# A decoder layer on eight cores: half of the second attention's values computed in the opening from unsplit data

## The chip, the cores and the metric

The kernel runs on the 8 cores of one Trainium2 chip. Each core has one of eight batches and all the weights; the cores don't talk to each other. The metric is the device time of one execution in microseconds, on the slowest core.

## The reference, cut to what matters

```python
x = x + attn(layernorm(x), Wq, Wk, Wv, Wo)             # causal, rotary; 32 query heads, 8 key heads of 32
x = x + xattn(layernorm(x), ctx, ctx, Wq, bq, Wk, bk, Wv, bv, Wo, bo)
x = x + ffn(layernorm(x), weight, weight_scale)        # activations quantised to fp8 by blocks of 128
# in xattn:
K = key @ Wk + bk
V = value @ Wv + bv        # key = value = ctx: (256, 1024) @ (1024, 256) on each core
```

x and ctx are (8, 256, 1024) in fp32. The second attention's keys and values come from ctx alone and depend on nothing computed before.

## The kernel before, in words

**Numbers in two parts.** A product in full precision is made of three fp32r matmuls on operands that were split: high is the operand rounded to fp32r, low is what remains. `product` (L844) issues high x high, low x high, high x low. The weights arrive as 512 KB chunks of 128 x 1024 (`CHUNK_NAMES`: K0.0, K0.1, Q0.0, V0.0, Q0.1, V0.1, Q0.2, ...; the digit after the letter is the attention). A chunk lands raw in one of 11 places of a ring, ScalarE writes its high part (`split_hi`, about 1.06 us) and GpSimd its low part (`split_lo`, 2.4 us), both in the order of the chunks. The raw chunk lies under the low part.

**Loads.** SP issues them in one order: the four quarters of x, K0.0, K0.1, the rotary tables, Q0.0 and so on. `load_up_to` waits where a ring place is still held. The context comes in two halves after O0.3, and GpSimd's `split_context` splits it in one go.

**The opening.** TensorE does 84 warm-up matmuls (`warm_up`, L865, bf16 128 x 128), waits for the normalised x, transposes it, transposes the ten bias rows, does 16 more warm-ups and waits until ScalarE (`transposed_high`) and VectorE (`transposed_low`) have drained the four banks of x. Then come the keys K0.0 and K0.1 (`project`, eight steps of three matmuls of 256 columns each), and after them the timeline of attention 0, which starts with Q0.0. Q0.0 uses bank 4, where K0.0 was. K0.0's bank is drained by `tile_rotate` (VectorE), `tile_high` (ScalarE, L520) and `tile_low` (VectorE, L673). ScalarE's program at this place is:

```python
for c in range(K_CHUNKS, HI_FIRST):       # Q0.0, V0.0, Q0.1, V0.1
    split_hi(act, scalar_copy, c)
for i in range(K_CHUNKS):
    tile_high(f"K0.{i}")
```

**Between the attentions.** TensorE ends the output projection O0, whose second half (rows 128 to 255) VectorE adds, normalises (`normalise`, L644) and hands back as the second tile of h. Meanwhile TensorE computes K1.0 and K1.1 and the first two of eight steps of V1.0, all from the context. Then it transposes the second tile of h (`transpose_in("h", 1)`, at `H1_AT`), does the other six steps of V1.0, waits for all four banks of h and begins the timeline of attention 1 with Q1.0. In slots 0 and 3 of that timeline `copied_keys` spreads K1.0 and K1.1 over banks 0 to 3, which are the banks of h's second tile (0 and 1), K1.0 (2) and K1.1 (3). V1.1, the other half of the values' contraction, is done in slots 15, 16 and 23, and in slot 25 VectorE adds the bias bv while it copies the values out (`values`, L689).

**Timelines.** `timeline(attn)` exists on TensorE, ScalarE and VectorE with the same slots; each of eight units is eight slots of projection, with its maxima, scores and products some slots behind. `HI_SLOTS` says in which slots ScalarE splits a chunk.

Of the kernel before, what the change touches and what calls it, by code (L numbers as in the profile page):

```python
# [12 lines left out]
FP32 = mybir.dt.float32  # L13
# [29 lines left out]
               + [f"K1.{i}" for i in range(K_CHUNKS)] + ["V1.0", "Q1.0", "Q1.1", "V1.1"]  # L43
               + [f"Q1.{i}" for i in range(2, UNITS)] + [f"O1.{i}" for i in range(O_CHUNKS)]
               + [f"F.{i}" for i in range(O_CHUNKS)])
CHUNK = {name: c for c, name in enumerate(CHUNK_NAMES)}
CHUNKS = len(CHUNK_NAMES)
# [5 lines left out]
assert sorted(LOAD_ORDER) == sorted(HI_ORDER) == sorted(CHUNK_NAMES)  # L53
# [5 lines left out]
for _name in CHUNK_NAMES:  # L59
# [11 lines left out]
HI_AT = [dict(zip(HI_SLOTS[0], HI_ORDER[HI_FIRST:CHUNK["V1.0"]])),  # L71
# [11 lines left out]
            + [("rows", 4), ("K0.0", 4), ("K0.1", 5), ("V0.0", 6), ("V0.1", 7)]  # L83
# [45 lines left out]
CONST_DMAS = 3  # L129
# [5 lines left out]
H0_AT, H1_AT = 5, 2  # L135
SECOND_HALF_AT = [0, 2]

WARM_UP = {"before x": 84, "x": 16, "before y": 0, "y": 16}
# [19 lines left out]
def decoder_layer(nc, x, ctx, chunks, bq2, bk2, bv2, bo2, wf_scale, cos_t, sin_t, out):  # L158
    stack = ExitStack()
    with stack:  # L160
# [15 lines left out]
        for n in ("hi", "lo"):  # L176
            c_raw.append(before_rounding(f"c_raw_{n}", [P, 2, D]))
            ct.append(sb(f"ct_{n}", [P, KT, T], FP32R))
        on = [sb(f"on_{n}", [P, UNITS, T], FP32R) for n in ("hi", "lo")]
# [28 lines left out]
        bv_sb = sb("bv_sb", [P, KV], FP32)  # L208
        bias_rows = sb("bias_rows", [BIAS_ROWS, P], FP32)
# [52 lines left out]
        ctx_in = sem("ctx_in")  # L262
# [104 lines left out]
        @block.sync  # L367
        def _(sp):
            loaded = [0]

            def load_up_to(c):
                while loaded[0] <= min(c, CHUNKS - 1):
                    n = CHUNK[LOAD_ORDER[loaded[0]]]
                    held = CHUNK_NAMES[BEFORE[n][-1]] if BEFORE[n] else "-"
                    if held[0] in "QK" or (held[0] == "V" and held[3:] == "1"):

                        wait_full(sp, held)
                    elif held[0] == "V":

                        sp.wait_ge(chunk_begun, CHUNK[f"V{held[1]}.1"] + 1)  # L380
                    elif BEFORE[n]:

                        sp.wait_ge(chunk_begun, BEFORE[n][-1] + 2)
                    elif PLACE[n][0] == "C":

                        wait_full(sp, "V1.1")
                    elif PLACE[n][0] == "H":

                        wait_full(sp, f"Q1.{UNITS - 1}")
                    elif PLACE[n][0] == "K":  # L390
# [3 lines left out]
                    loaded[0] += 1  # L394

            for tt in range(TT):
# [10 lines left out]
            for dst, src in ((bv_sb[:, :], bv2.unsqueeze(0).to_broadcast([P, KV])),  # L407
                             (ws_sb[:, :], wf_scale.rearrange("n k -> (n k)").unsqueeze(0).to_broadcast([P, KT * KT])),
                             (bo_sb[:, :], bo2.unsqueeze(0).to_broadcast([P, D]))):
                sp.dma_start(dst, src, allow_slow_non_contiguous=True).then_inc(const_in, 16)  # L410
            load_up_to(CHUNKS - 1)

        @block.gpsimd
        def _(pool):
# [84 lines left out]
        def _(act):  # L499
# [68 lines left out]
            for c in range(K_CHUNKS):  # L568
                split_hi(act, scalar_copy, c)
# [7 lines left out]
            for c in range(K_CHUNKS, HI_FIRST):  # L577
                split_hi(act, scalar_copy, c)
# [4 lines left out]
            split_hi(act, scalar_copy, CHUNK["V1.0"])  # L583
            for half in range(2):
                transposed_high("h", 0, half, ht)
            split_hi(act, scalar_copy, CHUNK["Q1.0"])
            rsqrt_guess(NORM["h"] + 1)
            tile_high("K1.0")
            split_hi(act, scalar_copy, CHUNK["Q1.1"])
            tile_high("K1.1")  # L590
            for half in range(2):
                transposed_high("h", 1, half, ht)
            split_hi(act, scalar_copy, CHUNK["V1.1"])
# [15 lines left out]
        def _(dve):  # L609
# [79 lines left out]
            def values(attn, tt):  # L689
# [149 lines left out]
        def _(pe):  # L839
# [57 lines left out]
            def project_values(attn, n, of_t):  # L897
# [4 lines left out]
                dst = take_bank(use) if k == 0 else bank(use)  # L902
                high, last = product(dst[:, 0:KV], [h[:, k, tt * P:(tt + 1) * P] for h in of_t],
                                     [h[:, kk, :] for h in w], k == 0, k == KT - 1)
                if n % KT == 0:
                    begin(name, high)
                if k == KT - 1:
                    last.then_inc(acc_full[BANK[use]], 1)
# [161 lines left out]
            for tt in range(TT):  # L1070
# [3 lines left out]
              .then_inc(acc_full[BANK["rows"]], 1)  # L1074
            warm_up("x")
# [85 lines left out]
```

## Time and profile before

| | us |
|---|---|
| median of three executions | 252.08 (251.09 to 252.23) |
| the profiled execution | 251.03 |
| its span, slowest core (5) | 249.2 |
| spans of all cores | 248.5 to 249.2 |
| TensorE busy | 233.9 (94%) |
| GpSimd busy | 150.8 (61%) |
| VectorE busy | 144.0 (58%) |
| ScalarE busy | 113.5 (46%) |
| loaded from memory | 28.2 MB |

The span goes from a core's first instruction to its last; the execution's time is that of the slowest core and what lies around it. Busy shares are means over stages of different kinds. Durations in the rows are those of the profiled execution. Names such as acc<-ht_hi,w_hi give the tile written and the tiles read; heads stands for banks 0 to 3 and acc for 4 to 7. Matmuls overlap, so their starts and not their durations give the pace.

### The profile page before, as it was taken

The numbers are of one execution on the slowest core, as the hardware profiler recorded it, in microseconds if no ns is written. First come the engines' busy times: TensorE is split into PE (matmuls) and PEld (weight loads), VectorE is DVE, ScalarE is ACT, GpSimd is POOL, SyncE is SP. The second block draws the span as 40 slices with busy tenths as digits, with TensorE's granted clock in tenths as the row PEclk, the third lists the DMA queues.
The fourth block names the chain that finished last, engine by engine and source line by source line (L and its number), as shares of the span: only waits on it lengthen the run. The fifth ranks groups of instructions, "written<-read, shape, count | busy, mean of one in ns | idle before, by whom it ended". The sixth has DMA issues, their size and how long they took to land.

```text
span 249.2 us, 6130 instructions; the slowest of 8 cores (248.5 to 249.2 us)
## 1 busy us (share of the span) xinstructions
PE 233.9 (94%) x2597; PEld 195.4 (78%) x2597; DVE 144.0 (58%) x291; ACT 113.5 (46%) x180; POOL 150.8 (61%) x82
## 2 busy tenths in 40 slices
PE   1979999999999989999999999999999999989994
PEld 1969988888889767678999887778876767868783
DVE  3635655568676772373734466675675237999332
ACT  2284532544766544505259536777665752010000
POOL 5099673157699733005269999888997995050500
PEclk9999999999999999999999999999999999999999
DMA  6999809851122200019960459122216020000022
GB/s 143 294 330 337 292 4 249 266 187 46 45 87 84 87 4 3 0 40 272 330 203 3 137 193 281 70 84 88 84 20 239 7 80 0 3 0 0 0 87 84
DMA packets 9119, 29.66 MB, mean 119 GB/s; under 512 B 1146, under 2 KB 1540, under 8 KB 9092
## 3 DMA queue, kind: packets, MB, share of 16 engines
q1 hardware_dynamic: 8496, 28.22, 36.4%
q10 hardware_dynamic: 596, 1.05, 1.1%
q8 instruction: 21, 0.34, 0.5%
q14 instruction: 6, 0.05, 0.1%
HBM read 28.22 MB, written 1.05 MB: 117 GB/s over the span
## 4 chain that ended last, share of the span: by engine, by line
PE 78%; DVE 11%; DMA 4%; issue 2%; ACT 2%; POOL 1%; SPq 1%; DVEq 0%
PE acc L846 14%; PE acc L847 12%; PE acc L848 12%; PE acc L1022 11%; PE heads L962 6%; PE heads L1007 6%; DMA w_raw<-in_chunks 4%; PE heads L848 3%; PE heads L846 3%; PE heads L847 3%; DVE mx L773 3%; PE heads L936 1%; PE heads L997 1%; PE acc L976 1%; PE heads L967 1%
## 5 line engine op out<-in xcount | busy, mean ns | idle before, releaser
L363 POOL TENSOR_TENSOR w_lo<-w_raw,w_hi 128x1024 fp32r<-128x1024 f32 x43 | 102.1, 2397 | 61.9 <-ACT w_hi L503 55.0
L503 ACT ACTIVATE w_hi<-w_raw 128x1024 fp32r<-128x1024 f32 x43 | 44.5, 1058 | 5.9 <-POOL w_raw L453 2.7
L846 PE MATMUL acc<-ht_hi,w_hi 128*128 128x256 f32 x144 | 43.3, 301 | 1.6 <-DVE ht_lo L661 1.6
L773 DVE TENSOR_REDUCE mx<-heads 128x4 fp32r<-128x1024 f32 (+1 forms) x32 | 33.5, 1088 | 15.7 <-PE heads L962 9.2
L847 PE MATMUL acc<-ht_hi,w_lo 128*128 128x256 f32 x144 | 40.6, 282 | 0.0
L848 PE MATMUL acc<-ht_lo,w_hi 128*128 128x256 f32 x144 | 40.6, 282 | 0.0
L846 PEld LDWEIGHTS acc<-ht_hi,w_hi 128*128 128x128 f32 x144 | 27.4, 190 | 6.1 <-issue 5.0
L847 PEld LDWEIGHTS acc<-ht_hi,w_lo 128*128 128x128 f32 x144 | 27.5, 191 | 0.2
L848 PEld LDWEIGHTS acc<-ht_lo,w_hi 128*128 128x128 f32 x144 | 27.5, 191 | 0.0
L543 ACT ACTIVATE probs_a<-heads 128x1024 f32<-128x1024 f32 (+1 forms) x16 | 13.8, 915 | 17.9 <-PE heads L1013 13.0
L543 ACT ACTIVATE probs_b<-heads 128x1024 f32<-128x1024 f32 (+1 forms) x16 | 13.8, 916 | 11.1 <-PE heads L1013 7.6
L846 PE MATMUL acc<-w_hi,on_hi 128*128 128x512 f32 x41 | 17.3, 422 | 0.3 <-DVE on_lo L792 0.3
L962 PE MATMUL heads<-keys,part 32*128 32x256 f32 (+1 forms) x384 | 15.5, 290 | 1.1 <-issue 0.8
L847 PE MATMUL acc<-w_hi,on_lo 128*128 128x512 f32 x41 | 16.1, 392 | 0.0
L848 PE MATMUL acc<-w_lo,on_hi 128*128 128x512 f32 x41 | 16.0, 391 | 0.0
L1007 PE MATMUL heads<-part,keys 32*128 32x256 f32 (+1 forms) x384 | 15.6, 283 | 0.0
L962 PEld LDWEIGHTS heads<-keys,part 32*128 32x128 f32 x384 | 12.6, 184 | 3.6 <-issue 2.9
L792 DVE TENSOR_TENSOR on_lo<-acc,on_hi 128x256 fp32r<-128x256 f32 x16 | 6.7, 422 | 14.8 <-ACT on_hi L560 14.8
L868 PE MATMUL acc<-identb 128*128 128x128 bf16 x132 | 10.2, 250 | 5.4 <-POOL ones_r L434 5.4
L1007 PEld LDWEIGHTS heads<-part,keys 32*128 32x128 f32 x384 | 13.7, 185 | 1.1
L868 PEld LDWEIGHTS acc<-identb 128*128 128x128 bf16 x132 | 9.7, 115 | 5.4 <-POOL ones_r L434 5.4
L846 PE MATMUL heads<-w_hi,on_hi 128*128 128x512 f32 x35 | 13.7, 393 | 0.0
(213 smaller groups left out, 487.0 us busy)
## 6 DMA issues: line engine op xcount, KB each, us to landing
w_raw<-in_chunks SPq DMA_DIRECT2D x43, 512.0 KB, 6.1
xres<-in_x SPq DMA_DIRECT2D x4, 256.0 KB, 4.7
c_raw_lo<-in_ctx SPq DMA_DIRECT2D x2, 512.0 KB, 8.9
out_x<-xres ACTq DMA_DIRECT2D x4, 256.0 KB, 2.4
bo_sb<-in_bo SPq DMA_DIRECT2D x1, 512.0 KB, 7.7
c_raw_hi<-in_chunks SPq DMA_DIRECT2D x1, 512.0 KB, 7.7
c_raw_lo<-in_chunks SPq DMA_DIRECT2D x1, 512.0 KB, 8.5
h_raw_hi<-in_chunks SPq DMA_DIRECT2D x1, 512.0 KB, 6.6
```

What stands on the lines that cost most here:

```text
L363: tensor_tensor(lo, raw_place(c), hi.bitcast(FP32), ALU.subtract).then_inc(lo_split[PLACE[c]], 1)
L503: return nc.scalar.activation(dst, src, ACT.Copy)
L543: nc.scalar.activation(probs[n % 2][:, kt, :, q0:S], by_block_of_heads[:, :, kt, q0:S], ACT.Exp, scale=SCALE).then_inc(exp_done, 1)
L773: nc.vector.reduce_max(mx[n % 2][:, qt, :].rearrange("p (g d) -> p g d", d=HD)[:, :, 0], by_block_of_heads[:, :, qt, 0:nk], AX.X).then_inc ...
L792: nc.vector.tensor_tensor(on[1][:, u, :], obank[n % 2], on[0][:, u, :].bitcast(FP32), ALU.subtract).then_inc(on_lo, 1)
L846: high = nc.tensor.matmul(dst, left[0], right[0], start=first, stop=False)
L847: nc.tensor.matmul(dst, left[1], right[0], start=False, stop=False)
L848: return high, nc.tensor.matmul(dst, left[0], right[1], start=False, stop=last)
L868: nc.tensor.matmul(acc[WARM_BANK][:, 0:P], identb[:, :], identb[:, :], start=True, stop=True)
L962: last = nc.tensor.matmul(by_block_of_heads[:, g, qt, 0:nk], q[rows, a, qt * P:(qt + 1) * P], keys[rows, u, b, 0:nk], start=i == 0 and not ...
L1007: last = nc.tensor.matmul(by_block_of_heads[:, g, kt, q0:S], left, right, start=causal and i == 0 and kt == 0, stop=(i == 3 and kt == 1) i ...
L1022: last = nc.tensor.matmul(dst[HD * g:HD * (g + 1), q0:S], left(kt), probs[n % 2][:, kt, g, q0:S], start=kt == 0, stop=kt == 1, tile_positi ...
```

## The change

Of the second attention's values, the first half of the contraction (chunk V1.0 with the context's first half) is computed in the opening, between the transpose of the bias rows and the wait for x's banks. It takes the place of the 16 warm-ups. The operands are the raw fp32 context and the raw fp32 weights, in eight fp32 matmuls, and not 24 fp32r matmuls on split parts. VectorE adds bv to the two sums and keeps them in `v1_half`; in slot 25 it adds `v1_half` and not bv. V1.0 leaves the ring and gets a tile of its own, which lies under `on`.

The first half of the context, V1.0 and bv are loaded early: the context's half and V1.0 between K0.0 and K0.1, bv after the rotary tables. ScalarE splits K0.1 after x and the bias rows, no longer before. Between the attentions V1.0's steps are gone: h's second tile is transposed before step 6 of K1.1, Q1.0 waits for h's banks in two halves, and K1.1 is taken out by ScalarE and VectorE after h's second tile.

```diff
-               + [f"K1.{i}" for i in range(K_CHUNKS)] + ["V1.0", "Q1.0", "Q1.1", "V1.1"]
+               + [f"K1.{i}" for i in range(K_CHUNKS)] + ["Q1.0", "Q1.1", "V1.1"]
...
-H0_AT, H1_AT = 5, 2
+H0_AT, H1_AT = 5, 6
-WARM_UP = {"before x": 84, "x": 16, "before y": 0, "y": 16}
+WARM_UP = {"before x": 84, "x": 0, "before y": 0, "y": 16}
...
+            load_up_to(CHUNK["K0.0"])
+            load_context(0)
+            sp.dma_start(v1_raw[:, :], chunks[CHUNK["V1.0"]]).then_inc(v1_in, 16)
             load_up_to(CHUNK["K0.1"])
             for dst, src in ((cos_sb, cos_t), (sin_sb, sin_t)):
                 sp.dma_start(dst[:, :], src).then_inc(rope_in, 16)
+            sp.dma_start(bv_sb[:, :], bv2.unsqueeze(0).to_broadcast([P, KV]), allow_slow_non_contiguous=True).then_inc(bv_in, 16)
             load_up_to(CTX_AFTER)
-            for i in range(2):
-                sp.dma_start(c_raw[1][:, i, :], ctx[:, i, :]).then_inc(ctx_in, 16)
+            load_context(1)
...
             def split_context():
-                pool.wait_ge(ctx_in, 32)
+                for i in range(2):
+                    pool.wait_ge(ctx_in[i], 16)
+                    wait_full(pool, f"early{i}")
...
-            for c in range(K_CHUNKS):
-                split_hi(act, scalar_copy, c)
+            split_hi(act, scalar_copy, CHUNK["K0.0"])
...
-            for c in range(K_CHUNKS, HI_FIRST):
+            for c in range(CHUNK["K0.1"], HI_FIRST):
                 split_hi(act, scalar_copy, c)
...
-                    dve.wait_ge(const_in, CONST_DMAS * 16)
-                    copied = nc.vector.tensor_tensor(v_sb[:, tt, :], bank(use)[:, 0:KV], bv_sb[:, :], ALU.add)
+                    dve.wait_ge(v1_begun, TT)
+                    copied = nc.vector.tensor_tensor(v_sb[:, tt, :], bank(use)[:, 0:KV], v1_half[:, tt, :], ALU.add)
...
+            dve.wait_ge(bv_in, 16)
+            for tt in range(TT):
+                use = f"early{tt}"
+                wait_full(dve, use)
+                nc.vector.tensor_tensor(v1_half[:, tt, :], bank(use)[:, 0:KV], bv_sb[:, :], ALU.add).then_inc(v1_begun, 1)
+                dve.wait_ge(v1_begun, tt + 1)
+                dve.sem_inc(acc_out[BANK[use]], 1)
             dve.wait_ge(rope_in, 32)
...
-            for i in range(K_CHUNKS):
-                tile_low(f"K1.{i}")
+            tile_low("K1.0")
             for half in range(2):
                 transposed_low("h", 1, half, ht)
+            tile_low("K1.1")
...
+                if name == "Q1.0" and k % (KT // 2) == 0:
+                    for tt in range(TT):
+                        wait_drained(pe, f"h{2 * tt + k // (KT // 2)}")
...
+            def early_values():
+
+                pe.wait_ge(ctx_in[0], 16)
+                pe.wait_ge(v1_in, 16)
+                for tt in range(TT):
+                    use = f"early{tt}"
+                    dst = take_bank(use)
+                    for k in range(KT // 2):
+                        last = nc.tensor.matmul(dst[:, 0:KV], kt_view(c_raw[1][:, 0, :], T)[:, k, tt * P:(tt + 1) * P],
+                                                kt_view(v1_raw[:, :], KV)[:, k, :], start=k == 0, stop=k == KT // 2 - 1)
                     last.then_inc(acc_full[BANK[use]], 1)
...
+            early_values()
             warm_up("x")
...
             for i in range(K_CHUNKS):
                 for k in range(KT):
+                    if i == K_CHUNKS - 1 and k == H1_AT:
+                        transpose_in("h", 1)
                     project(f"K1.{i}", k, ct)
-            for n in range(KT):
-                if n == H1_AT:
-                    transpose_in("h", 1)
-                project_values(1, n, ct)
-            for i in range(2 * TT):
-                wait_drained(pe, f"h{i}")
             timeline(1)
```

ScalarE's order between the attentions moves likewise: V1.1's split stands before h's second tile and `tile_high("K1.1")` after it.

## Rows read from the trace of the kernel before

**Rows 1.** The page: busy us and share of each engine; the slices' DMA share in tenths.
```profile
PE 233.9 (94%) x2597; PEld 195.4 (78%) x2597; DVE 144.0 (58%) x291; ACT 113.5 (46%) x180; POOL 150.8 (61%) x82
...
DMA  6999809851122200019960459122216020000022
```
**Rows 2.** The waits of TensorE, core 5: total us, times, longest.
```profile
PE acc L846 <- DVE ht_lo L661: 1.6, 1, 1.6
```
**Rows 3.** Spans of two cores: us, mean granted clock.
```profile
core 2: 248.8 us, clock 0.998
...
core 5: 249.2 us, clock 0.999
```
**Rows 4.** TensorE in order of time, core 5, opening: start, us, what, idle before.
```profile
14.24 1.07 PE L868 MATMUL acc<-identb 128*128 128x128 bf16 x16
16.90 0.36 PE L846 MATMUL acc<-ht_hi,w_hi 128*128 128x256 f32 x1 [1.59 <-DVE ht_lo L661]
...
22.92 0.36 PE L846 MATMUL acc<-ht_hi,w_hi 128*128 128x256 f32 x1
```
**Rows 5.** TensorE in order of time, core 2, opening.
```profile
14.03 1.07 PE L868 MATMUL acc<-identb 128*128 128x128 bf16 x16
16.14 0.36 PE L846 MATMUL acc<-ht_hi,w_hi 128*128 128x256 f32 x1 [1.05 <-DVE ht_lo L661]
...
22.54 0.36 PE L846 MATMUL acc<-ht_hi,w_hi 128*128 128x256 f32 x1 [0.42 <-DVEq L687]
```
**Rows 6.** The chain that ended last, core 2, opening: start, us, what.
```profile
7.63 12.90 DMA w_raw<-in_chunks
...
20.55 1.06 ACT w_hi L503
...
21.91 0.43 DVE part L680
...
22.40 0.14 issue
```
**Rows 7.** ScalarE in order of time, core 2, opening.
```profile
11.48 1.06 ACT L503 ACTIVATE w_hi<-w_raw 128x1024 fp32r<-128x1024 f32 x1 [0.19 <-DMA w_raw<-in_chunks]
...
14.93 2.05 ACT L503 ACTIVATE w_hi<-w_raw 128x1024 fp32r<-128x1024 f32 x2
19.30 1.06 ACT L503 ACTIVATE w_hi<-w_raw 128x1024 fp32r<-128x1024 f32 x1 [2.32 <-DMA w_raw<-in_chunks]
```
**Rows 8.** Stretches of core 2: busy us per engine, granted clock, DMA share, GB/s.
```profile
7.63:20.55 12.92, 11.71 (x135) 11.23 (x134) 7.49 (x19) 7.67 (x13) 7.83 (x4) 1.00 1.01 330
```
**Rows 9.** The chain that ended last, core 5: one unit's second product.
```profile
198.10 1.86 PE acc L1022 x32
```
**Rows 10.** TensorE in order of time, core 5, between the attentions.
```profile
119.79 0.28 PE L846 MATMUL heads<-ct_hi,w_hi 128*128 128x256 f32 x1
...
126.27 1.04 PE L875 MATMUL heads<-ident,xn 128*128 128x128 f32 x8
...
129.29 0.28 PE L846 MATMUL acc<-ht_hi,w_hi 128*128 128x256 f32 x1
...
129.65 1.09 PE L936 MATMUL heads<-part,pick 128*128 128x512 f32 x4
```
**Rows 11.** VectorE in order of time, core 5, the same stretch.
```profile
123.54 0.82 DVE L654 TENSOR_SCALAR xn<-xres,mv,rstd 128x1024 f32<-128x1024 f32 x1
...
126.30 0.48 DVE L684 SCALAR_TENSOR_TENSOR part<-heads,bias_sb,part 128x256 fp32r<-128x256 f32 x1 [1.55 <-ACT part L529]
127.53 1.29 DVE L661 TENSOR_TENSOR ht_lo<-heads,ht_hi 128x512 fp32r<-128x512 f32 x2 [0.74 <-ACT ht_hi L516]
```
**Rows 12.** ScalarE in order of time, core 5, the same stretch.
```profile
126.90 1.09 ACT L516 ACTIVATE ht_hi<-heads 128x512 fp32r<-128x512 f32 x2 [0.63 <-PE heads L875]
```
**Rows 13.** Stretches of core 2, TensorE alone: busy us and records, clock.
```profile
7.00:8.00 1.00, 1.00 (x12) 1.00 0.96 356
...
9.00:9.50 0.50, 0.50 (x13) 1.00 0.79 262
```

More of the change, by code:

```diff
@@ L42 @@
                + [f"Q0.{i}" for i in range(2, UNITS)] + [f"O0.{i}" for i in range(O_CHUNKS)]
-               + [f"K1.{i}" for i in range(K_CHUNKS)] + ["V1.0", "Q1.0", "Q1.1", "V1.1"]
+               + [f"K1.{i}" for i in range(K_CHUNKS)] + ["Q1.0", "Q1.1", "V1.1"]
                + [f"Q1.{i}" for i in range(2, UNITS)] + [f"O1.{i}" for i in range(O_CHUNKS)]
                + [f"F.{i}" for i in range(O_CHUNKS)])
+CHUNKS = len(CHUNK_NAMES)
+CHUNK_NAMES.append("V1.0")
 CHUNK = {name: c for c, name in enumerate(CHUNK_NAMES)}
-CHUNKS = len(CHUNK_NAMES)
 LOAD_ORDER = (CHUNK_NAMES[:CHUNK["O1.6"]] + ["F.0", "F.1", "O1.6", "O1.7", "F.4", "F.5", "F.6", "F.2", "F.3", "F.7"])
@@ L52 @@
 F_ORDER = [int(name[2:]) for name in HI_ORDER if name[0] == "F"]
-assert sorted(LOAD_ORDER) == sorted(HI_ORDER) == sorted(CHUNK_NAMES)
+assert sorted(LOAD_ORDER) == sorted(HI_ORDER) == sorted(CHUNK_NAMES[:CHUNKS])
 RING = 11
@@ L58 @@
 PLACE, _ring = [], 0
-for _name in CHUNK_NAMES:
+for _name in CHUNK_NAMES[:CHUNKS]:
     if _name[0] == "F" and int(_name[2:]) in F_PLACE:
@@ L70 @@
             (3, 5, 11, 13, 19, 21, 23, 27, 29, 35, 37, 43, 45, 51, 53, 59, 61, 67, 69, 75, 77)]
-HI_AT = [dict(zip(HI_SLOTS[0], HI_ORDER[HI_FIRST:CHUNK["V1.0"]])),
+HI_AT = [dict(zip(HI_SLOTS[0], HI_ORDER[HI_FIRST:CHUNK["Q1.0"]])),
          dict(zip(HI_SLOTS[1], HI_ORDER[CHUNK["Q1.2"]:CHUNKS - 1]))]
@@ L82 @@
 USE_BANK = ([(f"x{i}", i) for i in range(2 * TT)]
-            + [("rows", 4), ("K0.0", 4), ("K0.1", 5), ("V0.0", 6), ("V0.1", 7)]
+            + [("rows", 4), ("early0", 6), ("early1", 7), ("K0.0", 4), ("K0.1", 5), ("V0.0", 6), ("V0.1", 7)]
             + [(f"K0.{i} {g}", g) for i in range(K_CHUNKS) for g in range(G)]
@@ L128 @@
 VALUES_AT = 25
-CONST_DMAS = 3
+CONST_DMAS = 2
 CONSTS = 12
@@ L178, in decoder_layer @@
             ct.append(sb(f"ct_{n}", [P, KT, T], FP32R))
+        v1_raw = before_rounding("v1_raw", [P, D])
         on = [sb(f"on_{n}", [P, UNITS, T], FP32R) for n in ("hi", "lo")]
@@ L208, in decoder_layer @@
         bv_sb = sb("bv_sb", [P, KV], FP32)
+        v1_half = sb("v1_half", [P, TT, KV], FP32)
         bias_rows = sb("bias_rows", [BIAS_ROWS, P], FP32)
@@ L261, in decoder_layer @@
         x_in = [sem(f"x_in{i}") for i in range(2 * TT)]
-        ctx_in = sem("ctx_in")
+        ctx_in = [sem(f"ctx_in{i}") for i in range(2)]
+        v1_in = sem("v1_in")
+        bv_in = sem("bv_in")
+        v1_begun = sem("v1_begun")
         raw_in = {p: sem(f"raw_in_{p}") for p in PLACES}
@@ L394, in load_up_to, with load_context @@
                     loaded[0] += 1
+            def load_context(i):
+                sp.dma_start(c_raw[1][:, i, :], ctx[:, i, :]).then_inc(ctx_in[i], 16)
             for tt in range(TT):
@@ L402, in _ @@
                 sp.dma_start(dst[:, :], src).then_inc(rope_in, 16)
+            sp.dma_start(bv_sb[:, :], bv2.unsqueeze(0).to_broadcast([P, KV]), allow_slow_non_contiguous=True).then_inc(bv_in, 16)
             load_up_to(CTX_AFTER)
-            for i in range(2):
-                sp.dma_start(c_raw[1][:, i, :], ctx[:, i, :]).then_inc(ctx_in, 16)
+            load_context(1)
             load_up_to(CONST_AFTER)
-            for dst, src in ((bv_sb[:, :], bv2.unsqueeze(0).to_broadcast([P, KV])),
-                             (ws_sb[:, :], wf_scale.rearrange("n k -> (n k)").unsqueeze(0).to_broadcast([P, KT * KT])),
+            for dst, src in ((ws_sb[:, :], wf_scale.rearrange("n k -> (n k)").unsqueeze(0).to_broadcast([P, KT * KT])),
                              (bo_sb[:, :], bo2.unsqueeze(0).to_broadcast([P, D]))):
@@ L582, in _ @@
             rsqrt_guess(NORM["h"])
-            split_hi(act, scalar_copy, CHUNK["V1.0"])
+            split_hi(act, scalar_copy, CHUNK["Q1.0"])
             for half in range(2):
                 transposed_high("h", 0, half, ht)
-            split_hi(act, scalar_copy, CHUNK["Q1.0"])
+            split_hi(act, scalar_copy, CHUNK["Q1.1"])
             rsqrt_guess(NORM["h"] + 1)
             tile_high("K1.0")
-            split_hi(act, scalar_copy, CHUNK["Q1.1"])
-            tile_high("K1.1")
+            split_hi(act, scalar_copy, CHUNK["V1.1"])
             for half in range(2):
                 transposed_high("h", 1, half, ht)
-            split_hi(act, scalar_copy, CHUNK["V1.1"])
+            tile_high("K1.1")
             timeline(1)
@@ L901, in project_values @@
                 w = weights(name, KV) if n % KT == 0 else [kt_view(h, KV) for h in place(CHUNK[name])]
-                dst = take_bank(use) if k == 0 else bank(use)
+                first = 0 if attn == 0 else KT // 2
+                dst = take_bank(use) if k == first else bank(use)
                 high, last = product(dst[:, 0:KV], [h[:, k, tt * P:(tt + 1) * P] for h in of_t],
-                                     [h[:, kk, :] for h in w], k == 0, k == KT - 1)
+                                     [h[:, kk, :] for h in w], k == first, k == KT - 1)
                 if n % KT == 0:
@@ L907, in project_values @@
                 if k == KT - 1:
+                    last.then_inc(acc_full[BANK[use]], 1)
+            def early_values():
[7 more added lines that the diff above has]
+                                                kt_view(v1_raw[:, :], KV)[:, k, :], start=k == 0, stop=k == KT // 2 - 1)
                     last.then_inc(acc_full[BANK[use]], 1)
```

## The prediction, made before the changed kernel was run

> **What bounds the kernel now.** I read the page first: TensorE is busy for 233.9 of 249.2 us, far ahead of every other engine [rows 1]. Then its waits: after its warm-up it hardly waits; the one long wait is 1.6 us for the last rounded half of the transposed x, in the opening [rows 2]. So before its last stage the kernel is a queue of TensorE work, and a microsecond added to or taken from that queue should reach the end. I checked that over cores. Core 5 starts Q0.0 at 22.92 and spans 249.2; core 2 starts it at 22.54 and spans 248.8 [rows 3, 4, 5]. What follows Q0.0's start is 226.28 us on one and 226.26 us on the other. Hence the sum: span = start of Q0.0 + 226.3 - what the middle gives back, taken on the slowest core.
>
> Third view, the chain that ended last in the opening of core 2. It doesn't run through TensorE's own work: it is a DMA landing, ScalarE's split of it at 20.55, VectorE's tile_low at 21.91, TensorE at 22.54 [rows 6, 5]. That split is chunk V0.1, the last of the six that ScalarE takes before tile_high("K0.0"). K0.0's bank is free for Q0.0 only after tile_high and tile_low. So on core 2 V0.1's split already starts Q0.0: start = split of V0.1 + 1.99. Its wait of 0.42 us there is that chain [rows 5]. Core 5 has no such wait: its start is K0.0's + 6.02 [rows 4].
>
> **The change, part by part.** The sum is made against the profiled execution (span 249.2, time 251.03, so 1.83 around the span). The median shown is 252.08, 1.05 above it, with runs from 251.09 to 252.23; I carry the difference over to the median.
>
> *Middle, removed.* V1.0's 24 products go. From K1.0's start at 119.79 to the transposes at 126.27 lie 54 products [rows 10], 0.12 us each: 24 x 0.12 = 2.88 us off. The transposes themselves stay.
>
> *Middle, cover lost.* Before, six steps of V1.0 (18 products, 2.16 us) lay between the transposes of h's second tile and Q1.0; now only k = 6 and 7 of K1.1 (six products, 0.72). Transposes now start 14 steps after K1.0's start: 14 x 0.36 = 5.04. The normalised tile is complete at 123.54 + 0.82 = 124.36, 4.57 after K1.0's start [rows 11], so this is not late. From a transpose start T ScalarE begins its copies at T + 0.63 [rows 10, 12], VectorE its two subtractions at T + 1.26, the first over at T + 1.90, the second at T + 2.55 [rows 11]. Q1.0 k = 0 waits for the first: T + 1.90, plus 0.14 (the step from VectorE's end to TensorE on core 2 [rows 6]), with up to 0.35 allowed, as several waits stand there: 7.08 to 7.29. I take 7.2 after K1.0's start, against 9.50 before [rows 10]. Its k = 4 comes 1.44 later and the second half is then ready. One thing more: tile_low("K1.1") now stands behind both subtractions (over at T + 2.55 + 0.48 = T + 3.03), and the fourth key product of slot 0 takes its bank. It would be issued at T + 2.16 + 0.36 + 3 x 0.25 = T + 3.27 (0.25 from four in 1.09 [rows 10]), so 0, at most 0.2. The middle gives back 9.50 - 7.2 - 0.1 = 2.2 us; bounds 1.9 and 2.5. ScalarE and GpSimd each lose one split there, behind TensorE's work: 0. The ring of places is one chunk shorter, so later loads are released earlier, and TensorE waited for none of them: 0.
>
> *Opening, added to TensorE.* Eight fp32 products 128x128 by 256 columns, in place of 16 warm-ups (1.07 us, themselves inside the wait). The trace has no such product. Nearest: the products with the probabilities, fp32, 256 columns, in four column groups side by side. 16 of them are 32 records in 1.86 us [rows 9]: four rounds of 0.465. I take 0.465, so 3.72 us. Below: two records at the fp32r pace, 0.24 each product, 1.9 us; above: the groups' records don't overlap as I read them, twice the price, 7.4 us. They need V1.0's raw chunk, third in the queue after x. On core 2 the second was in by 11.48 [rows 7]; one chunk (0.524 MB at 330 GB/s [rows 8]) is 1.59 us, so 13.1; TensorE is free for them at 14.03 [rows 5]. End 17.75, K0.0 starts then instead of 16.14: +1.6. On core 5: 14.24 + 3.72 = 17.96 for 16.90, +1.1 [rows 4]. Left alone, that is core 2's Q0.0 at 17.75 + 6.02 = 23.77.
>
> The Trainium skill, FP8 and Floating Point Precision, TensorE Precision Notes, has true fp32 as four passes through the array. As an estimate from that, 4 x 256 columns at 2.4 GHz are 0.43 us, 3.4 us for the eight, and the sum would be the same, for the reason that follows.
>
> *Opening, the queue.* Half of the context (0.524 MB), V1.0 (0.524) and bv (0.131) are issued on SP ahead of Q0.0, V0.0, Q0.1 and V0.1. SP's three more issues hide, as V0.1 is issued at 7.63 and lands 12.9 us later [rows 6]; the bytes don't. Over that stretch the DMA engines are full, share 1.01, 330 GB/s [rows 8], and the page's slices stand at 8 or 9 tenths from 6 to 31 us [rows 1]. So 1.18 MB / 330 = 3.6 us: V0.1's split on core 2 moves from 20.55 to 24.1 (bounds 3.0, as the split may start a little after the landing, and 4.4, if the small packets of bv or other splits add). ScalarE still splits V0.1 before tile_high("K0.0"): that loop ends at HI_FIRST as before, and K0.1's split has now joined it behind x. So Q0.0 starts at 24.1 + 1.99 = 26.1 against 23.8 by TensorE's own work. The early products are thus hidden behind this stall, and the stall costs 26.1 - 22.54 = 3.6 us on core 2. On core 5 TensorE does not wait for V0.1 today [rows 4], so there it is less.
>
> Hidden beside it: K0.1's split after x (ScalarE free at 14.93 [rows 7], lower part out some 3.5 later, 18.5, wanted at 17.75 + 2.88 = 20.6; without cover, its lateness goes 1:1 onto K0.1); VectorE's two additions of bv (about 0.4 each, between x's last subtraction and K0.0's rotation at 20.6; the wait for bv, some 17, has K0.0's rotation behind it, free for 3 us); GpSimd's split of the context, which now also waits for banks long full. K0.1's rotation starts after tile_low("K0.0"), as on core 2 today, and the key products follow at their old distance.
>
> *Sum.* Core 2: 26.1 + 226.3 - 2.2 = 250.2 us against a slowest span of 249.2: +1.0, rounded down to +0.9, since the slowest landing of eight cores need not grow by all of it. Time 251.9 in the profiled execution, 253.0 as median.
>
> **The rivals.**
> *Queue harmless.* If V0.1's landing moves by under 1.2 us (23.77 - 22.54), TensorE's products set Q0.0: 23.8 on core 2, 24.0 on core 5. Slowest: 24.0 + 226.3 - 2.2 = 248.1, -1.1, 251.0. For it: on core 5 TensorE doesn't wait for V0.1 today. Against: a full DMA [rows 8].
> *Slower: the clock.* TensorE stands still on core 2 from about 23.5 (17.75 + 48 x 0.12) to 26.1, longer than any wait after its warm-up today [rows 2]. In the opening the warm-ups go at 12 per us at first and at 26 per us after 9 us [rows 13], the two levels 1.2 and 2.4 GHz, though the granted clock reads 1.00 in both. If that standstill brings the low level back, work begun at 26.1 pays as the opening's does: some 3.6 us at half speed, 1.8 lost: +2.7, 254.8. It decides if the pace of Q0.0's products is 0.24 and not 0.12. Against: 1.6 us of waiting at 16.90 left the next pace at 0.12.
> The Trainium skill, TensorE: Matmul & The Clock Gate, Part 1, says the default is throttled and activity releases it, an idle stretch putting it back; it speaks for this rival.
> *Slower: fp32 at the upper bound.* 7.4 us: core 5's K0.0 at 21.7, Q0.0 at 27.7, + 226.3 - 2.2 = 251.8: +2.6, 254.7. Against: records of 256 columns begin 0.058 us apart on average [rows 9], which one group alone could not do.
>
> **How the numbers follow.** Forecast case 0.62, its own range 252.0 to 254.2 (landing 3.0 to 4.4, middle 1.9 to 2.5); queue harmless 0.18; clock 0.10; fp32 price 0.08; others 0.02. Half a percent, 1.26 us, is about what this measurement can tell. Of the forecast case 0.43 is within, 0.16 above, 0.03 below; harmless splits 0.07 faster and 0.11 within; clock and price are slower. So 0.10 faster, 0.54 same, 0.36 slower. Range 251.0 to 254.6: it takes in most of "harmless" and leaves out the two slow rivals.
>
> **What would show it.** After: eight fp32 products as 16 records in about 3.7 us from 14 us; V0.1's split at 23 to 24.5, Q0.0's start 2.0 behind it, with a wait on tile_low's release; K1.0's start to Q1.0's start 7.1 to 7.6 with a wait for ht_lo of 0.4 to 0.8; all else at its old distances. Wrong if V0.1 lands before 21.5, if the pace after the standstill is 0.24, or if a new wait stands behind Q1.0's start.

## The result and the profile after

The changed kernel takes 256.46 us (median of four executions, 256.10 to 256.68), the kernel before beside it 251.59 us. The ratio is 1.0192, 95% interval 1.0157 to 1.0227: slower by some 4.8 us. The forecast was 253.0, with a range that ended at 254.6.

The spans of the profiled execution come first, as they do in any reading, each core with its mean granted clock; those of before are in [rows 3].

```profile
core 0: 248.4 us, clock 0.998
core 1: 254.3 us, clock 0.987
core 2: 253.3 us, clock 0.992
core 3: 248.2 us, clock 0.998
core 4: 253.5 us, clock 0.993
core 5: 248.1 us, clock 1.000
core 6: 247.6 us, clock 1.000
core 7: 254.1 us, clock 0.992
```

There are two kinds of core. Four end at 247.6 to 248.4 us, earlier than any core before; four end at 253.3 to 254.3 us, and these have the lower clock. Each pair of neighbours (0 and 1, 2 and 3, 4 and 5, 6 and 7) has one quick and one slow core, in each of the four executions. The metric takes the slowest.

The page of core 1, the slowest: busy times and two rows of the 40 slices (the clock in tenths; the share of the DMA engines in tenths).

```profile
PE 236.1 (93%) x2573; PEld 196.9 (77%) x2573; DVE 144.6 (57%) x293; ACT 112.9 (44%) x179; POOL 148.4 (58%) x81
...
PEclk9999589999999999999999999999999999999999
DMA  6979981562202220003982417222205020000022
```

The clock's row has a 5 in the fifth slice (25 to 32 us) that was not there before, and the DMA row a 7 in its third slice, where [rows 1] had a 9.

Next, ScalarE's splits on core 1 in order of time (start, us, what, idle before). The three rows are K0.1, Q0.0 and V0.1.

```profile
15.51 1.06 ACT L516 ACTIVATE w_hi<-w_raw 128x1024 fp32r<-128x1024 f32 x1 [0.77 <-DMA w_raw<-in_chunks]
20.71 1.06 ACT L516 ACTIVATE w_hi<-w_raw 128x1024 fp32r<-128x1024 f32 x1 [4.14 <-DMA w_raw<-in_chunks]
...
25.53 1.06 ACT L516 ACTIVATE w_hi<-w_raw 128x1024 fp32r<-128x1024 f32 x1 [0.87 <-DMA w_raw<-in_chunks]
```

V0.1's split starts at 25.53. In the kernel before it started at 18.87 on this core and at 20.55 on the latest. And the chain that ended last goes through it, as on core 2 before [rows 6]:

```profile
9.34 16.17 DMA w_raw<-in_chunks
...
25.53 1.06 ACT w_hi L516
...
26.90 0.44 DVE part L691
...
27.39 0.14 issue
```

The four steps are the landing, the split, tile_low("K0.0") and TensorE's start. TensorE on core 1, the early products and Q0.0 (16 records are eight fp32 products):

```profile
14.38 3.69 PE L940 MATMUL acc<-v_raw,c_raw_lo 128*128 128x256 f32 x16 [0.34 <-DMA v_raw<-in_chunks]
...
27.52 0.55 PE L864 MATMUL acc<-ht_hi,w_hi 128*128 128x256 f32 x1 [3.71 <-DVEq L698]
```

and on core 0:

```profile
13.71 3.72 PE L940 MATMUL acc<-v_raw,c_raw_lo 128*128 128x256 f32 x16
...
24.37 0.35 PE L864 MATMUL acc<-ht_hi,w_hi 128*128 128x256 f32 x1 [1.19 <-DVEq L698]
```

The eight products take 3.69 to 3.72 us. Q0.0 starts 1.99 us after V0.1's split on both cores (27.52 - 25.53; 24.37 - 22.38), and on four others; cores 5 and 6 don't wait for it. Core 1 has stood still for 3.71 us ahead of it, core 0 for 1.19.

What follows Q0.0's start is not the same length any more: 248.4 - 24.37 = 224.0 us on core 0, but 254.3 - 27.52 = 226.8 on core 1. Stretches of core 1 after its stop show why (TensorE's busy us and records, granted clock, DMA share, GB/s):

```profile
26.00:28.00 2.00, 0.47 (x2) 0.61 0.94 305
28.00:30.00 2.00, 2.00 (x11) 0.50 1.01 338
30.00:33.00 3.00, 3.00 (x14) 0.50 1.02 305
...
34.00:36.00 2.00, 2.00 (x19) 1.00 0.94 360
```

The clock is at half, that is 1.2 GHz, from within the stop until past 33 us, and back at 2.4 GHz from 34 us on. The traffic of core 1 in the opening, in the same columns:

```profile
12.00:14.00 2.00, 2.00 (x20) 1.00 0.95 332
14.00:16.00 2.00, 1.66 (x9) 1.00 0.46 135
16.00:18.00 2.00, 2.00 (x11) 1.00 0.70 223
```

and of its pair partner, core 0:

```profile
14.00:16.00 2.00, 2.00 (x11) 1.00 1.06 393
16.00:18.00 2.00, 2.00 (x14) 1.00 1.00 370
```

From 14 to 18 us core 1 moves 135 and 223 GB/s with its engines half idle, while core 0 moves 393 and 370, more than any core did before. Before, every core had over 300 GB/s in that stretch.

Between the attentions, core 0: the transposes of h's second tile and Q1.0's first product, for the second and third of [rows 10].

```profile
126.23 1.04 PE L893 MATMUL heads<-ident,xn 128*128 128x128 f32 x8
...
128.45 0.36 PE L864 MATMUL acc<-ht_hi,w_hi 128*128 128x256 f32 x1 [0.47 <-DVE ht_lo L672]
```

Q1.0 starts 2.22 us after the transposes begin, with 5.04 from K1.0's start ahead of them: 7.26 against 9.50 before. The wait is 0.47 us.

### The profile page after: what moved, and what is told of

It is laid out like the page before. It is cut to its first block, busy times and chain, and to the rows that moved or that the text cites. A ratio compares the mean times of both kernels' runs of the same rounds, so it can differ in the third digit from the quotient of the medians.

```text
span 254.3 us, 6089 instructions; the slowest of 8 cores (247.6 to 254.3 us)
## 1 busy us (share of the span) xinstructions
PE 236.1 (93%) x2573; PEld 196.9 (77%) x2573; DVE 144.6 (57%) x293; ACT 112.9 (44%) x179; POOL 148.4 (58%) x81
## 3 DMA queue, kind: packets, MB, share of 16 engines
q10 hardware_dynamic: 596, 1.05, 1.1%
HBM read 28.22 MB, written 1.05 MB: 115 GB/s over the span
## 4 chain that ended last, share of the span: by engine, by line
PE 73%; DVE 10%; DMA 6%; SPq 3%; issue 2%; ACT 2%; POOL 1%; DVEq 0%
PE acc L864 13%; PE acc L865 11%; PE acc L866 11%; PE acc L1056 10%; DMA w_raw<-in_chunks 6%; PE heads L996 6%; PE heads L1041 6%; PE heads L866 3%; PE heads L864 3%; PE heads L865 3%; DVE mx L784 2%; PE heads L970 2%; PE heads L1031 1%; SPq L399 1%; PE acc L1010 1%
## 5 line engine op out<-in xcount | busy, mean ns | idle before, releaser
L369 POOL TENSOR_TENSOR w_lo<-w_raw,w_hi 128x1024 fp32r<-128x1024 f32 x42 | 99.7, 2395 | 69.3 <-ACT w_hi L516 62.2
L864 PE MATMUL acc<-ht_hi,w_hi 128*128 128x256 f32 x144 | 44.5, 309 | 4.2 <-DVEq L698 3.7
L516 ACT ACTIVATE w_hi<-w_raw 128x1024 fp32r<-128x1024 f32 x42 | 43.7, 1060 | 7.8 <-DMA w_raw<-in_chunks 6.5
L865 PE MATMUL acc<-ht_hi,w_lo 128*128 128x256 f32 x144 | 41.6, 289 | 0.0
L866 PE MATMUL acc<-ht_lo,w_hi 128*128 128x256 f32 x144 | 41.5, 288 | 0.0
L864 PEld LDWEIGHTS acc<-ht_hi,w_hi 128*128 128x128 f32 x144 | 28.3, 197 | 8.8 <-issue 7.6
L865 PEld LDWEIGHTS acc<-ht_hi,w_lo 128*128 128x128 f32 x144 | 28.4, 198 | 0.2
L866 PEld LDWEIGHTS acc<-ht_lo,w_hi 128*128 128x128 f32 x144 | 28.4, 197 | 0.0
L886 PE MATMUL acc<-identb 128*128 128x128 bf16 x116 | 8.9, 249 | 5.4 <-POOL ones_r L445 5.4
L865 PE MATMUL heads<-w_hi,on_lo 128*128 128x512 f32 x35 | 13.6, 390 | 0.0
```

What stands on the lines that cost most here:

```text
L369: tensor_tensor(lo, raw_place(c), hi.bitcast(FP32), ALU.subtract).then_inc(lo_split[PLACE[c]], 1)
L516: return nc.scalar.activation(dst, src, ACT.Copy)
L864: high = nc.tensor.matmul(dst, left[0], right[0], start=first, stop=False)
L865: nc.tensor.matmul(dst, left[1], right[0], start=False, stop=False)
L866: return high, nc.tensor.matmul(dst, left[0], right[1], start=False, stop=last)
L886: nc.tensor.matmul(acc[WARM_BANK][:, 0:P], identb[:, :], identb[:, :], start=True, stop=True)
```

## The experiments

Unless said, each is an edit of the changed kernel. Two theories stood at first for the late V0.1 on half of the cores. *A*: the 128 packets of 1 KB with which bv is spread over 128 partitions, all from the same 1 KB of memory, hold up one core of each pair. *B*: only the bytes count, the more of them are asked for at once. A third question was what the halved clock costs.

**bv alone early** (an edit of the kernel before):

```diff
+            sp.dma_start(bv_sb[:, :], bv2.unsqueeze(0).to_broadcast([P, KV]), allow_slow_non_contiguous=True).then_inc(const_in, 16)
             load_up_to(CTX_AFTER)
...
-            for dst, src in ((bv_sb[:, :], bv2.unsqueeze(0).to_broadcast([P, KV])),
```

> The kernel before with bv alone loaded early, after the rotary tables and ahead of Q0.0, nothing else moved. Theory A (its small packets from one address starve one core of a pair): on about four cores the traffic drops to 100 to 200 GB/s for 2 to 4 us, V0.1's split starts 2 to 4 us later there and Q0.0 with it, 1 to 3 us more in all. Theory B (only bytes count): 0.13 MB at 330 GB/s, V0.1 lands 0.4 us later on all, Q0.0 moves by 0.4 us on the core that waits for it, and the time is within 0.5 us of before.

Measured: 254.62 us, ratio 1.0101 (1.0046 to 1.0155). 0.13 MB makes the old kernel 1% slower. The traffic of core 2, then of core 0:

```profile
12.00:14.00 2.00, 2.00 (x22) 1.00 0.54 42
14.00:16.00 2.00, 0.81 (x15) 1.00 1.07 256
```

```profile
12.00:14.00 2.00, 2.00 (x21) 1.00 0.85 322
```

Cores 1, 2, 5 and 7 fall to 42 to 87 GB/s from 12 to 14 us, one of each pair again; the other four keep 322 to 387. V0.1's split moves by 1.8 to 4.1 us on those four and by -1.3 to +0.4 on the others, and Q0.0 then starts at 24.35 to 25.32 on the four. Theory B allowed 0.4 us. So bv's early load brings the dip. One of the four executions took 278.63 us, with a mean clock of 0.82 on four cores; the last section comes back to it.

Which part of theory A does it? It is not the size of the packets alone. The two rotary tables, 128 packets of 1 KB each as well, but from 128 rows of memory, go through the queue just ahead of it, and in the kernel before each core moves 298 to 352 GB/s from 10 to 12 us, while most of them pass. What is left, above all, is that its 128 packets come from one row. No run spreads bv in another way, so this part is argued and not shown.

**bv late**, in the changed kernel, loaded after O0.5 as it was before, and added by GpSimd ahead of the output bias:

```diff
-            sp.dma_start(bv_sb[:, :], bv2.unsqueeze(0).to_broadcast([P, KV]), allow_slow_non_contiguous=True).then_inc(bv_in, 16)
...
+            for dst, src in ((bv_sb[:, :], bv2.unsqueeze(0).to_broadcast([P, KV])),
...
-                nc.vector.tensor_tensor(v1_half[:, tt, :], bank(use)[:, 0:KV], bv_sb[:, :], ALU.add)
+                nc.vector.tensor_copy(v1_half[:, tt, :], bank(use)[:, 0:KV])
...
+            for tt in range(TT):
+                nc.gpsimd.tensor_tensor(v1_half[:, tt, :], v1_half[:, tt, :], bv_sb[:, :], ALU.add)
```

> The changed kernel, but bv is loaded at its old place after O0.5 and GpSimd adds it to the kept sums between the attentions (two additions of 128 x 256, ahead of the output bias). Theory A, the small packets: the 128 packets of 1 KB with which bv is spread, all read from the same 1 KB, starve the DMA rings of one core in each pair from 14 to 18 us. Without them every core moves 330 GB/s or more there, ScalarE's split of V0.1 starts by 23.5 us on all cores (25.5 to 26.7 on four of them before), TensorE's stop before Q0.0 is under 2 us, the granted clock stays at 1.00, and the slowest span is 249 to 250 us, 5 less. Theory B, the bytes: one core of a pair falls behind because 1 MB more is asked for at once; bv is only 0.13 MB of it, four cores still split V0.1 after 25 us, the clock still halves on them and the span stays at 253 to 255.

Measured: 267.25 us, ratio 1.0629. The dip was gone as theory A said, with no core under 270 GB/s from 12 to 18 us. V0.1's split started at 22.0 to 24.9 us, on three cores later than the 23.5 expected, and two cores still stood for 2.5 us ahead of Q0.0. The time was not as expected: the granted clock fell to 0.81 at about 21 us, on all cores and for some 160 us (on core 5 until about 182). Core 5:

```profile
18.00:20.00 2.00, 2.00 (x16) 1.00 1.01 344
20.00:22.00 2.00, 2.00 (x18) 0.92 1.00 313
22.00:24.00 2.00, 2.00 (x17) 0.81 1.00 236
100.00:120.00 20.00, 19.48 (x218) 0.81 0.01 2
```

The time of this run says nothing on bv. It was run again:

> bv late, the same kernel as the first variant, for its time: there the granted clock stood at 0.81 on all eight cores for 160 us, and the dip of the traffic was gone. At a clock of 1.00 theory A (bv's packets cause the dip) says: V0.1's split starts at 22.3 to 24.5 us on all cores, Q0.0 2.0 us later, the stop is 1 to 2.5 us, the clock halves on one core in eight or none, slowest span 249 to 251, so 251 to 253 in all, 4 us less than the changed kernel and about as before the change. Theory B (bytes only): 256.

Measured: 252.28 us, ratio 1.0018 (0.9986 to 1.0049): 4.2 us less than the changed kernel. In the profiled execution V0.1's split starts at 21.3 to 23.4 us on all eight cores. Core 1's traffic:

```profile
12.00:14.00 2.00, 1.82 (x17) 1.00 1.01 356
14.00:16.00 2.00, 1.93 (x9) 1.00 1.07 379
16.00:18.00 2.00, 2.00 (x13) 1.00 1.02 317
```

On core 0 a stop of 1.91 us was followed by the halved clock, and it alone spans 250.9 us; the others span 247.7 to 248.9.

**K0's tile_high first**, bv left early:

```diff
-            for c in range(CHUNK["K0.1"], HI_FIRST):
-                split_hi(act, scalar_copy, c)
-            for i in range(K_CHUNKS):
-                tile_high(f"K0.{i}")
+            for name in ("K0.1", "Q0.0", "V0.0"):
+                split_hi(act, scalar_copy, CHUNK[name])
+            tile_high("K0.0")
+            split_hi(act, scalar_copy, CHUNK["Q0.1"])
+            tile_high("K0.1")
+            split_hi(act, scalar_copy, CHUNK["V0.1"])
```

> The changed kernel with ScalarE's order alone altered: tile_high of K0.0 stands ahead of the splits of Q0.1 and V0.1, tile_high of K0.1 ahead of that of V0.1. Theory of the prediction: V0.1's landing holds Q0.0 only through ScalarE's order. Then Q0.0 starts 6.0 us after K0.0 on every core, at 23.7 to 24.6, TensorE stops for under 0.5 us, the clock never falls, and the slowest span is 248 to 249 (Q0.0's start + 226.3 - 2.2), about 250 us in all, 1 to 2 faster than before the change, although V0.1 still lands after 25 us on four cores. Rival: the late chunks are needed soon after on TensorE anyway (V0.0 at Q0.0 + 4 us, Q0.1 at + 5, each with 2.4 us of GpSimd behind ScalarE), the stop only moves from Q0.0 to V0.0 or Q0.1, the clock falls there and the span stays above 252.

Measured: 270.03 us, ratio 1.0704, with the same clock of 0.81. Run again:

> K0's tile_high first, the same kernel as the second variant, for its time at a clock of 1.00. bv is early here and the dip of the traffic stays. The prediction's mechanism says the wait on V0.1 is ScalarE's order alone: Q0.0 starts 6.0 us after K0.0; on the four cores with the dip Q0.0's weights or V0.0's may come late and cost up to 1 us; slowest span 248 to 250, time 250 to 252. If instead the late chunks hold TensorE for 2 us or more on the cores with the dip, the clock halves there and the span is 252 or more, as on one core of the first execution, where the low part of a chunk came 2.7 us late.

Measured: 251.56 us, ratio 1.0000 (0.9967 to 1.0033): 4.9 us less than the changed kernel, though the dip is still there (122 to 186 GB/s from 14 to 16 us on five cores). The stops of 3.6 us and more are gone; in two of the ten executions one core still shows a lower clock (0.993, 253.1 and 253.8 us). The longest stop left in the profiled execution stands on core 3:

```profile
24.82 0.36 PE L866 MATMUL acc<-ht_hi,w_hi 128*128 128x256 f32 x1 [1.12 <-DVEq L700]
```

It waits 1.12 us: V0.0's split, now the last one ahead of K0.0's tile_high, started at 22.83 us there. So the two edits each take away the cost in a different place: one the late landing, one what waits for it.

**Warm-ups in the stop:**

```diff
                     project(f"K0.{i}", k, ht)
+            take_bank("V0.0")
+            for _ in range(50):
+                nc.tensor.matmul(acc[WARM_BANK][:, 0:P], identb[:, :], identb[:, :], start=True, stop=True)
             timeline(0)
```

> The changed kernel with 50 more warm-up matmuls (2.8 us at the full clock) on TensorE between K0.1 and Q0.0, where it stands still for 3.6 to 4.4 us on four cores. If the halved clock after that stop costs what the spans say (what follows Q0.0's start takes 225.4 to 226.8 us on those four cores and 224.1 on the others), then the granted clock stays at 1.00, the rest takes 224.1 on all cores, Q0.0's start on the slow cores is as late as before (27.5 to 28.6) and the slowest span is 251.6 to 252.8, 1.4 to 2.7 less. If the halved clock costs nothing and these cores are slower for another reason, the span stays at 254. On the four quick cores Q0.0 starts up to 2.6 us later, which the slowest core hides.

Measured: 270.47 us, ratio 1.0749, again with 0.81. Run again:

> Warm-ups in the stop, the same kernel as the third variant, for its time away from the clock of 0.81. Theory (the half clock after the stop costs 1.4 to 2.8 us): what follows Q0.0's start takes 224.1 us on every core and no core shows a granted clock under 0.998; slowest span 251.6 to 253, time 253.5 to 255, 2 to 3 us less than the changed kernel. Rival (the half clock costs nothing): 256.5 to 257.5.

Measured: 255.17 us, ratio 1.0146 (1.0101 to 1.0191), 1.3 us less than the changed kernel and 0.2 above what was expected. The intervals of the two ratios overlap; the single cores say more. Core 3 and core 1, TensorE's row of Q0.0's start, then their spans:

```profile
27.93 0.35 PE L864 MATMUL acc<-ht_hi,w_hi 128*128 128x256 f32 x1 [1.59 <-DVEq L698]
```

```profile
29.27 0.36 PE L864 MATMUL acc<-ht_hi,w_hi 128*128 128x256 f32 x1 [2.35 <-DVEq L698]
```

```profile
core 1: 254.9 us, clock 0.993
...
core 3: 252.3 us, clock 0.999
```

Core 3 starts Q0.0 later than core 1 of the changed kernel and stays at the full clock: 252.3 - 27.93 = 224.4 us follow, not 226.8. Core 1 still stood for 2.35 us after the 50 warm-ups, its clock fell for a while, and 225.6 follow. The late landing costs the same as ever here; what is gone is the clock's part. The expectation that no core would show a lower clock missed by core 1; in the three other executions no core did.

**The changed kernel again**, since three edits of it had met 0.81:

> The changed kernel once more, beside the others. In the three variants of it so far the granted clock fell to 0.81 on all cores at about 21 us and stayed there for 160 us, and one of them (more warm-ups after K0.1) is the changed kernel word for word up to about 24 us. Theory: the fall belongs to the changed kernel's opening and depends on the execution or the chip; then it shows here too, with spans of 264 to 269 us. Rival: each variant's own edit brings it; then this run has a clock of 0.99 to 1.00 and a time of 256.5, as in its first four executions.

Measured: 257.32 us, ratio 1.0232 (1.0173 to 1.0291), with clocks of 0.986 to 1.000 in four of five executions: the first result holds. The fifth, 271.22 us, had four cores at mean clocks of 0.881 to 0.887, so the changed kernel itself can meet that clock, and not only edits of it.

**Two of eight early products.** Kept are the first product of each tile, six are left out; the values lack three quarters of that half.

```diff
-                    for k in range(KT // 2):
+                    for k in range(1):
...
-                                                kt_view(v1_raw[:, :], KV)[:, k, :], start=k == 0, stop=k == KT // 2 - 1)
+                                                kt_view(v1_raw[:, :], KV)[:, k, :], start=True, stop=True)
```

> The changed kernel with two of the eight early fp32 products left out of nothing else: only the first 128 of the 512 elements of this half of the contraction enter the kept sums, so three quarters of that half are missing from the values. Loads, banks, additions and order stay. Theory: the dense fp32 products of eight cores at once, 3.7 us from 14 us on, bring the clock of 0.81 that follows some us later; with a quarter of them it stays at 1.00 and the time is that of the stop alone, 254 to 257 us, since the stop waits for V0.1 and not for TensorE. Rival: the rest of the opening brings it (the load of the memory, or all cores in step), then 0.81 shows here too, at 264 to 270 us.

Measured: 256.33 us, ratio 1.0209 (1.0170 to 1.0248). Leaving out 2.8 us of work on TensorE changes nothing: it was hidden ahead of the stop, which is 4.8 to 6.2 us long on the four slow cores here. None of its four executions met the clock of 0.81; but only one of five of the whole kernel beside it did, so the question of what brings 0.81 is not answered by it.

**The bytes alone** (an edit of the kernel before): both halves of the context between K0.0 and K0.1, bv late.

> The kernel before with both halves of the context (1.05 MB) loaded between K0.0 and K0.1, bv left late, nothing else moved. The queue alone: 1.05 MB at 330 GB/s are 3.2 us more in front of V0.1, its split starts at 22 to 23.7 us, Q0.0 2.0 us later at 24 to 25.7, 1.6 to 3.2 us later than before; no dip of the traffic, TensorE's stop stays under 2.5 us and the clock at 1.00 on nearly all cores; time 253.5 to 255. Rival (the queue is harmless): 252.

Measured: 256.90 us, ratio 1.0232 (1.0199 to 1.0265), 2 us over what was expected. The expectation forgot the order of ScalarE that the change had altered and this kernel had not. ScalarE on core 1: K0.1's split, the copies of x, V0.1's split; then TensorE's start of K0.0, and the clock of the stretch in which it lies.

```profile
15.25 1.06 ACT L503 ACTIVATE w_hi<-w_raw 128x1024 fp32r<-128x1024 f32 x1 [4.46 <-DMA w_raw<-in_chunks]
16.21 2.04 ACT L516 ACTIVATE ht_hi<-heads 128x512 fp32r<-128x512 f32 x4
...
22.84 1.06 ACT L503 ACTIVATE w_hi<-w_raw 128x1024 fp32r<-128x1024 f32 x1 [0.49 <-DMA w_raw<-in_chunks]
```

```profile
19.67 0.55 PE L846 MATMUL acc<-ht_hi,w_hi 128*128 128x256 f32 x1 [4.74 <-DVE ht_lo L661]
```

```profile
18.00:20.00 2.00, 0.33 (x1) 0.85 0.99 348
```

K0.1's split stands ahead of x's copies, now waits for its landing, and TensorE stops for 4.2 to 5.2 us ahead of K0.0. The clock halves on all eight cores after it: from K0.0's start to Q0.0's takes 7.4 to 8.5 us and not 6.0. This stop and the halved clock make the time; V0.1 is split long before Q0.0 needs it. What follows Q0.0's start is 226.2 to 226.4 us, as in the kernel before. V0.1's split starts at 22.2 to 23.3 us, 3.4 us later than before in the mean over the cores, and no core's traffic falls below 243 GB/s from 12 to 18 us. That is the price of the bytes by themselves, where 1.05 MB were reckoned at 3.2.

**Both mends together**, bv late and tile_high first:

> The changed kernel with both mends: bv late and added by GpSimd, and tile_high of K0.0 and K0.1 ahead of the last splits. If the clock of 0.81 stays away: Q0.0 starts 6.0 us after K0.0 on every core, no dip of the traffic, slowest span 248.0 to 248.6, time about 250, 1 to 2 us faster than before the change. If the clock falls from 21 us for 160 us as in the variants with one mend: spans of 263 to 265 on all cores, even closer together than there, time 265 to 267.

One of six executions took 250.19 us with all clocks at 1.00; in the other five, 265.5 to 266.1 us, cores 4 and 5 had a mean clock of 0.886 and the other six 1.00. The kernel before, beside it on the same chip, had the same two cores at 0.888 in two of seven executions. Hence once more:

> Both mends together, once more and in more rounds: in its first six executions one ran undisturbed, at 250.2 us with spans of 247.2 to 248.4, and TensorE had no stop before Q0.0. The sum says the same: K0.0 starts 1.1 to 1.6 us later than before the change, the middle gives back 2.2, so 0.6 to 1.1 us less than the kernel before, a ratio of 0.995 to 0.998. If the middle gives back nothing, the ratio is 1.004 to 1.006.

Measured: 250.30 us (249.85 to 250.86, twelve executions), ratio 0.9954 (0.9934 to 0.9973). This one is faster than both kernels, by about half a percent against the kernel before. Core 0, K0.0's start, K0.1's last step, Q0.0's start, and two spans:

```profile
17.91 0.47 PE L869 MATMUL acc<-ht_hi,w_hi 128*128 128x256 f32 x1
...
23.48 0.28 PE L869 MATMUL acc<-ht_hi,w_hi 128*128 128x256 f32 x1
...
24.04 0.36 PE L869 MATMUL acc<-ht_hi,w_hi 128*128 128x256 f32 x1
```

```profile
core 0: 248.1 us, clock 1.000
core 1: 247.3 us, clock 1.000
```

Q0.0 starts 6.13 us after K0.0 (before the change 6.02), with no stop. What follows is 248.1 - 24.04 = 224.1 us.

## Why the prediction was wrong

**What bounds the kernel, and the sum's form: held.** Span = Q0.0's start + what follows, on the slowest core, gives every span above, as long as what follows is taken at the clock that the core had. That Q0.0 starts 1.99 us behind V0.1's split held to the hundredth on the six cores that wait for it.

**The middle: held.** Forecast 2.2 us given back; 7.26 for 9.50 is 2.24, and 224.0 to 224.2 us follow Q0.0's start where the clock is whole (226.3 less 2.2 is 224.1).

**The early products: held.** 3.69 to 3.72 us for 3.72 forecast, and hidden behind the stop, as the kernel with two of them showed.

**The queue: this step failed.** The term was 1.18 MB / 330 GB/s = 3.6 us, V0.1's split at 24.1, with 4.4 us as the upper bound "if the small packets of bv or other splits add". It priced bv by its bytes and took all cores as alike. On four cores the split started at 25.5 to 26.7, and on the other four at 20.6 to 22.4. bv alone, priced at 0.4 us, moved the split of one core of each pair by 1.8 to 4.1 us. The dip is there with bv early in either kernel and gone with bv late. The bytes of the context and V1.0 cost about what was reckoned: with bv late the split came 2.6 to 3.7 us later in the mean over the cores, for 3.2. On core 1 bv's part is 25.53 - 24.1 = 1.4 us more than the term.

**The clock: a second step failed, as a case apart.** It was given 0.10, against the forecast case, for a stop of 2.6 us (23.5 to 26.1). The stop was 3.6 to 4.4 us on the slow cores, and there the rest took 225.4 to 226.8 us and not 224.1: 1.3 to 2.7 us. The rival's price, 1.8, lies between. Where warm-ups shortened the stop to under 2 us, it went. The Trainium skill, TensorE: Matmul & The Clock Gate, Part 1, has activity release the throttle and an idle stretch put it back; the rows of core 1 agree, 0.50 after the stop and 1.00 again a few us into work. The chance was too small as well: over all kept traces, 17 of 17 stops ahead of Q0.0 of 2.3 us and more were followed by the halved clock, and of seven of 1.9 to 2.2 us two were. The stop of the forecast case was itself of that length. So the two errors are not independent: the later landing made the longer stop, and the clock fell after it. I had given the range to one or the other.

Together on core 1: the forecast span of 250.2, + 1.4, + 2.7 = 254.3, as measured. On core 7 the same sum is 250.2, + 2.5 (26.65 - 24.1), + 1.4 = 254.1, as measured too. For the median a third, smaller term missed the other way: 1.05 us were carried over from the profiled execution to the median, and 0.36 came (256.10 to 256.46).

One reading of rows was loose without harm. The 26 warm-ups per us [rows 13] were 13 records touched by half a us, and such a count takes in those that lie across its edges; from 9 to 10 us the same view counts 22. The price of the clock did not rest on it.

## What to carry to other kernels

A transfer that is small in bytes can be dear in the queue, as the one that spreads bv's row over all partitions was here; load it where nothing urgent stands behind it. When loads are moved ahead, follow each engine's own order to the last thing that it does before the next urgent one: here moving two lines of ScalarE took away as much as removing the cause did, 4 to 5 us. And when a stop grows, its price is not its length alone, as the clock may fall in it; reckon both in one case and not as rivals.

## What the runs showed of the hardware

With bv early one core of each pair fell to 42 to 237 GB/s, in stretches of 2 us and for 2 to 6 us in all (in three of the kept traces both cores of a pair did), and a partner reached up to 416; which of the two it was changed from execution to execution. The Trainium skill, HBM Reference, Specifications, says that the two cores of a pair share one domain's bandwidth of about 716 GB/s. Core 1's 135 beside core 0's 393 make 528, which is under that limit, and with bv late cores 4 and 5 moved 391 and 366 in the same stretch; so bandwidth alone does not explain the dip. Why reads of one row should starve only one of the two stays open.

A stop of TensorE in the middle of dense work, where the fall of the clock came with it, cost 1.3 to 2.7 us on top of its length, as the clock stood at 0.50 for 3 to 7 us. The fall did not always come inside the stop: on core 0 with bv late (run again) the stop of 1.91 us ended at 25.35, and the clock was at 0.94 from 25 to 26 us and at 0.50 from 26 to 29.

Another fall, to a granted clock of 0.81, came and went with the execution and the chip. In the three edits run first it held from about 21 us on for some 160 us, on six or all eight cores, and they were 15 to 18.5 us slower than when they were run again elsewhere. It was not the change's own: the kernel before had it on two cores in two of seven executions on another chip (267 us), and the kernel before with bv alone early, which has no fp32 product in the opening, in one of four (278.63 us, four cores). On the chip where it was most frequent, 14 of 14 executions with the early fp32 products had it and 1 of 11 without them; on the next one, six of 15 with them (five of the six in one kernel; four of the 15 were of the kernel with two products) and two of 11 without; on the last, none of either. Whether the early fp32 products make it likelier is not settled by this. The Trainium skill, TensorE: Matmul & The Clock Gate, Part 1, tells of a limiter on peak current that takes a whole die to 13/16 of the clock once three of its cores run dense matmuls, and holds it while the load lasts. 0.81 is that figure; the rest differs here: all eight cores ran dense matmuls at 1.00 in most executions, the fall took cores 4 and 5 alone in the kernel with both mends, with 6 and 7 at 1.00, and on core 5 above it ended at about 182 us, in dense work.
